# Spectral layer, mixing stage: weights in 1 KB pieces, 64-column stationary blocks built by three engines, loop unrolled

## The chip, the cores and the metric

The kernel runs on one core of a Trainium2 chip. Its engines are TensorE (PE, with the weight load PEld listed apart), VectorE (DVE), ScalarE (ACT), GpSimd (POOL) and the sync engine (SP), which here only issues DMAs. The metric is the device time of one execution in microseconds (us), lower is better.

## What is computed

x has 8 images of 256 x 256 pixels with 64 channels, float32. One layer normalizes x by groups of two channels (32 groups), and runs a spectral convolution beside a 64 x 64 linear map:

```
x_ft = rfft2(group_norm(x))                       # per image and channel
out0 = einsum('nixy,xyio->noxy', x_ft[:, :, :32, :32], W0)     # W0, W1: 32 x 32 x 64 x 64 complex
out1 = einsum('nixy,xyio->noxy', x_ft[:, :, 224:, :32], W1)
y = irfft2(out_ft)                                # out0, out1 placed in it, the rest is zero
return x + silu(y + group_norm(x) @ res_w + res_b)
```

The einsum over i is the **mixing stage**: for each of 64 x 32 frequencies (64 kept rows kh, 32 kept columns kw) a complex 64 x 64 matrix of its own is applied to 8 images. The matrices are 67 MB in all and each is used once.

## The kernel before

All data is float32. The program has three stages, each engine's order is written out by hand, and semaphores tie the engines together.

**Stage 1** (forward transform, to about 476 us) reads x once, into a ring of eight 16 KB-per-partition slots, from the queue of SP (`load_duos`, 1 KB pieces). PE does `along_w` (line 645), then `turn` (661), and `along_h` (674), whose 16 calls per image are interleaved, two at a time, with `along_w` of the next image. DVE measures the group statistics (473) and ends with the scales of an image, ACT copies PSUM out and writes `spectrum` (384, 386). `along_h` leaves a spectrum whose partition axis is (parity of kw, channel): 2 x 64.

**Mixing stage** (about 476 to 698 us), 64 steps, one per row kh. Step s of a turn of eight uses ring slot s, so eight steps' weights can be in the ring. A step is:

- SP: `load_weights`, two DMAs of 512 KB (line 258), once the step eight before it is done (`mix_done`). A partition is (parity of kw, channel i) and holds 16 pieces of 512 bytes, the (o, real/imaginary) row of one channel.
- DVE: `combine`, four small operations for each half of the partitions (559 to 562, for two special rows 553 to 556), writes the step's stationary operands into `blocks`: for 16 pairs of frequencies and two parts v a 128 x 32 matrix, 32 columns = 2 frequencies x 8 images x 2, with zeros off the diagonal. The zeros are set once by a memset (544). `blocks` has four buffers.
- PE: 32 matmuls of 128 x 32 stationary by 128 x 64 moving, four groups g of 32 output partitions (line 715), in a loop of eight turns.
- ACT: every two steps `mix_copy` copies a PSUM bank (409) and stores it to the tensor `mixed_modes` in HBM (413, 256 KB).

PE's records in the trace are two per matmul: 32 matmuls of a step are 64 records of PE and 64 of PEld.

**Stage 3** (inverse transform, from about 714 us to the end) begins when POOL has read the mixed modes back (324), and reads x a second time and writes out. After the last step of mixing, the path to it is the last store, that read-back, POOL's copy (335) and PE's first `along_h_back` (728). GpSimd is otherwise idle; between the stages it only stores the scales to HBM and loads them again (313, 316).

Of the kernel before, what the change touches and what calls it, by code (L numbers as in the profile page):

```python
# [22 lines left out]
N, R, C, MODE = 8, 256, 64, 32  # L23
P = 128
KW, KH = MODE, 2 * MODE
KP = KW // 2
# [32 lines left out]
def constant_table():  # L59

    t = np.zeros((P, T_ALL))
    w = QUAD * (np.arange(P) % C)[:, None] + np.arange(QUAD)[None, :]
    kw = np.arange(KW)
    a = 2 * np.pi * ((w[:, :, None] * kw) % R) / R
    t[:, T_FW:T_GH] = (np.stack([np.cos(a), -np.sin(a)], 2) / R).reshape(P, -1)
    kh = np.concatenate([np.arange(MODE), np.arange(R - MODE, R)])
    q = np.arange(P)
    h = (2 * CHUNK * (q // CHUNK) + DUO * (q % DUOS) + q // DUOS % DUO)[:, None] + np.arange(2)[None, :] * CHUNK
    b = 2 * np.pi * ((h[:, :, None] * np.arange(MODE + 1)) % R) / R
    cos, sin = np.cos(b), np.sin(b)  # L70
# [12 lines left out]
    t[:, T_ID:T_MASK] = np.eye(P)  # L83
    t[:, T_MASK:] = (q[:, None] % C) // (C // GROUPS) == np.arange(GROUPS)
    return t.astype(np.float32)


def spectral_layer(nc, x, w0, w1, res_w, res_b, table, out):
# [9 lines left out]

    w0_rows = w0.rearrange("x (q two) i o r -> (two i) x q (o r)", two=2)
    w1_rows = w1.rearrange("x (q two) i o r -> (two i) x q (o r)", two=2)  # L100
    mixed = nc.dram_tensor("mixed_modes", [KH, P, 4 * C], fp32).ap()
# [4 lines left out]
    with ExitStack() as ctx:  # L106
# [3 lines left out]
        def sem(name):  # L110
# [8 lines left out]
        ones = sb("ones", [P, P])  # L119
        w_lin = sb("w_lin", [C, C])  # L120
        w_quad = sb("w_quad", [P, 2, C])
# [27 lines left out]
        duo_slot = [ring[:, s, :].rearrange("p (s f) -> p s f", f=QUAD * C) for s in range(XSLOTS)]  # L149
        w_slot = [ring[:, s, :].rearrange("p (q o r) -> p q o r", q=KP, r=2) for s in range(XSLOTS)]  # L150
# [39 lines left out]
        w_loaded = [sem(f"w_loaded{s}") for s in range(XSLOTS)]  # L190
        blocks_ready = sem("blocks_ready")
        mix_done = sem("mix_done")
# [26 lines left out]
        def _(sp):  # L219
# [12 lines left out]
            for s in range(4):  # L232
                sp.dma_start(spare[0:1, 4 + s:5 + s], table[0:1, 0:1]).then_inc(mixed_stored[s], 16)
            sp.dma_start(w_lin[:, :], res_w).then_inc(res_loaded, 16)
            for r in range(BAND):
# [73 lines left out]
        def _(pool):  # L309
            pool.memset(ones[:, :], 1.0).then_inc(ones_set, 1)  # L310

            pool.wait_ge(chan_ready, N)
            pool.dma_start(scale_dram, scale_all[0:C, :]).then_inc(scales_stored, 16)
            pool.wait_ge(scales_stored, 16)
# [42 lines left out]
        def _(act):  # L357
# [56 lines left out]

            with act.Fori(0, 8) as it:
                for m in range(4):
                    mix_copy(it, m)

# [33 lines left out]
        def _(dve):  # L452
# [72 lines left out]
            for n in range(N - 1):  # L525
# [17 lines left out]
            dve.wait_ge(turned, FILLS // 2 * N)  # L543
            nc.vector.memset(blocks.rearrange("p b q v k n r -> p (b q v k n r)"), 0.0).then_inc(blocks_cleared, 1)
            dve.wait_ge(spectrum_copied, 4 * N)
            nc.vector.tensor_tensor(spectrum[0:C, 0, 0, 0, :], spectrum[0:C, 0, 0, 0, :], dc_all[0:C, :], ALU.add
                                    ).then_inc(blocks_cleared, 1)
            dve.wait_ge(blocks_cleared, 2)
            def combine(rows, k, sign, out):

                if k == 0 or k == MODE:
                    even = spectrum[rows, k + k - (k > 0), :, :, :]
# [4 lines left out]
                even, odd = spectrum[rows, k, :, :, :], spectrum[rows, MODE - 1 + k, :, :, :]  # L557
                add, sub = (ALU.add, ALU.subtract) if sign > 0 else (ALU.subtract, ALU.add)
# [4 lines left out]

            for it in range(8):
                for s in range(8):
                    dve.wait_ge(mix_done, 8 * it + s + 1)
                    k, sign = (4 * it + s, 1) if s < 4 else (MODE - 4 * it - (s - 4), -1)
# [52 lines left out]
        def _(pe):  # L620
# [44 lines left out]
            def along_h(n, q):  # L665
# [3 lines left out]
                for ri in range(2):  # L669
                    for half in range(2):  # L670
                        for odd in range(2):
                            m = half * 2 * KW + ri * KW + 2 * q + odd
# [28 lines left out]
            for n in range(N):  # L701
                nc.tensor.matmul(psum[0:1, 4, n * C:(n + 1) * C], shift_all[0:C, n:n + 1], w_lin[:, :],
                                 start=True, stop=True).then_inc(shifts_summed, 1)


            with pe.Fori(0, 8) as it:
                for s in range(8):
                    pe.wait_ge(blocks_ready, 8 * it + s + 1)
                    pe.wait_ge(w_loaded[s], 32 * (it + 1))
                    if s % 2 == 0:  # L710
                        pe.wait_ge(mix_banks, 4 * it + s // 2 + 1)
                    for t in range(4):
                        for v in range(2):
                            for g in range(4):
                                ins = nc.tensor.matmul(  # L715
                                    psum[32 * g:32 * (g + 1), s // 2, (4 * (s % 2) + t) * C:(4 * (s % 2) + t + 1) * C],
                                    blocks[:, s % 4, 4 * t + g, v, :, :, :].rearrange("p k n r -> p (k n r)"), w_slot[s][:, 4 * t + g, :, v],
                                    start=v == 0, stop=v == 1)
                    ins.then_inc(mix_done, 1)
# [112 lines left out]
```

## Time and profile before

| | |
|---|---|
| median of 3 runs | 1493.85 us (1493.09 to 1497.48) |
| the profiled execution | 1503.84 us, its span 1502.0 us |
| busy over the span: PE, PEld, DVE, ACT, POOL | 84%, 54%, 74%, 34%, 4% |
| DMA | 490.28 MB, mean 326 GB/s |
| instructions executed | 52,604 |
| mean granted TensorE clock | 0.902 of full speed |

The span is from the first to the last instruction of the profiled execution. Shares are means over three stages with different limits, so the stages have to be read apart. PEclk is the granted clock as a share of 2.4 GHz: 0.50 is 1.2 GHz.

### The profile page before, as it was taken

What the parts mean: (1) busy time and instruction counts of PE and PEld (TensorE: products, weight loads), DVE (VectorE), ACT (ScalarE), POOL (GpSimd) and SP (SyncE); (2) the same over time, 40 slices, a digit from 0 to 9 for tenths busy, and PEclk for the clock granted to TensorE, in tenths of its full rate; (3) what the DMA queues carried; (4) which work ended last, traced back from release to release, by engine and by line L of the source; (5) the groups of instructions that cost most, each with busy time, mean ns of one, the idle gap of its engine ahead of it and who ended that gap; (6) DMA issues with size and microseconds to landing.
All of it is one profiled execution on the core that took longest, in us unless ns stands there. A gap on an engine that the chain in (4) does not pass through costs nothing.

```text
span 1502.0 us, 52604 instructions
## 1 busy us (share of the span) xinstructions
PE 1261.7 (84%) x23602; PEld 815.7 (54%) x23602; DVE 1108.2 (74%) x2347; ACT 510.5 (34%) x716; POOL 54.3 (4%) x58
## 2 busy tenths in 40 slices
PE   4789789789777555553699999999999999999997
PEld 1334334334335544442566667666676766666664
DVE  4888887987986644442078888888888888788886
ACT  1323424424424100000244444444444444444332
POOL 0000000000000000001300100101001010000000
PEclk9999999999999655555799999999999999999999
DMA  9999999989998999999769999999999999999996
GB/s 317 323 319 299 321 295 306 312 284 305 309 290 230 316 311 311 307 309 263 215 209 364 364 388 353 389 368 361 390 347 393 369 366 388 358 358 357 365 372 256
DMA packets 415370, 490.28 MB, mean 326 GB/s; under 512 B 11594, under 2 KB 281930, under 8 KB 415178
## 3 DMA queue, kind: packets, MB, share of 16 engines
q1 hardware_dynamic: 404010, 470.62, 94.5%
q0 software_dynamic: 2464, 8.40, 2.4%
q10 hardware_dynamic: 8704, 8.39, 1.7%
q8 instruction: 158, 2.59, 0.7%
q14 instruction: 34, 0.28, 0.1%
HBM read 344.76 MB, written 142.61 MB: 324 GB/s over the span
## 4 chain that ended last, share of the span: by engine, by line
PE 59%; SPq 11%; DMA 11%; DVE 9%; ACT 6%; issue 3%; POOL 0%; DVEq 0%; ACTq 0%; POOLq 0%
PE psum L741 17%; PE psum L753 15%; PE psum L764 10%; PE psum L728 9%; SPq L258 8%; DMA ring<-x 7%; DVE cells L473 6%; PE psum L645 6%; SPq L225 4%; DMA ring<-w 4%; ACT work L371 3%; PE psum L715 2%; ACT spectrum L384 2%; ACT work L364 1%; DVE early L473 1%
## 5 line engine op out<-in xcount | busy, mean ns | idle before, releaser
L594 DVE TENSOR_TENSOR ring<-psum,ring 128x512 f32<-128x512 f32 x512 | 329.2, 685 | 141.4 <-PE psum L764 135.9
L427 ACT ACTIVATE work<-psum 128x1024 f32<-128x1024 f32 x256 | 248.4, 1023 | 390.5 <-PE psum L753 390.3
L588 DVE STREAM_TRANSPOSE work<-ring 128x2048 f32<-128x2048 f32 x128 | 294.6, 2302 | 57.4 <-PE psum L741 43.4
L645 PE MATMUL psum<-ring,const 64*64 64x512 f32 x2048 | 256.0, 641 | 70.8 <-ACT work L364 39.6
L473 DVE BATCH_NORM_STATS2 cells<-ring 128x6 f32<-128x256 f32 x800 | 263.5, 410 | 67.5 <-DMA ring<-x 67.5
L741 PE MATMUL psum<-work,w_cur 32*64 32x512 f32 x4096 | 268.1, 604 | 1.4 <-issue 0.7
L753 PE MATMUL psum<-const,spectrum 64*128 64x256 f32 x2048 | 250.2, 384 | 0.0
L764 PEld LDWEIGHTS psum<-const,work 64*128 64x128 f32 x4096 | 157.8, 139 | 117.5 <-issue 103.0
L715 PE MATMUL psum<-ring,work 128*32 128x64 f32 x4096 | 118.4, 300 | 104.1 <-DMA ring<-w 93.2
L753 PEld LDWEIGHTS psum<-const,spectrum 64*128 64x128 f32 x2048 | 186.6, 188 | 21.4 <-issue 1.6
L645 PEld LDWEIGHTS psum<-ring,const 64*64 64x64 f32 x2048 | 80.5, 143 | 202.8 <-issue 145.2
L764 PE MATMUL psum<-const,work 64*128 64x64 f32 x4096 | 175.5, 225 | 1.5 <-DVE ring L594 1.5
L715 PEld LDWEIGHTS psum<-ring,work 128*32 128x32 f32 x4096 | 105.4, 162 | 117.0 <-issue 111.5
L728 PE MATMUL psum<-const,work 128*32 128x128 f32 x4096 | 140.1, 280 | 26.7 <-POOL work L335 16.4
L364 ACT COPY work<-psum 128x512 f32<-128x512 f32 x128 | 69.9, 592 | 238.5 <-PE psum L645 238.5
L741 PEld LDWEIGHTS psum<-work,w_cur 32*64 32x64 f32 x4096 | 80.7, 131 | 99.6 <-issue 87.7
L728 PEld LDWEIGHTS psum<-const,work 128*32 128x32 f32 x4096 | 108.1, 111 | 36.3 <-issue 28.6
L559 DVE TENSOR_TENSOR work<-spectrum 64x128 f32<-64x128 f32 x124 | 35.7, 288 | 96.0 <-PE psum L715 94.7
L434 ACT COPY spectrum<-psum 128x512 f32<-128x512 f32 x128 | 75.1, 586 | 73.5 <-PE psum L728 73.3
L674 PEld LDWEIGHTS psum<-const,work 128*64 128x64 f32 x2048 | 65.0, 137 | 47.3 <-issue 45.6
L409 ACT COPY work<-psum 128x512 f32<-128x512 f32 x32 | 18.8, 586 | 205.5 <-PE psum L715 205.5
L473 DVE BATCH_NORM_STATS2 early<-ring 128x6 f32<-128x256 f32 x224 | 73.8, 410 | 10.8 <-DMA ring<-x 10.8
(60 smaller groups left out, 494.0 us busy)
## 6 DMA issues: line engine op xcount, KB each, us to landing
ring<-x SPq DMA_DIRECT2D x256, 512.0 KB, 8.5
ring<-x SPq DMA_DIRECT2D x128, 1024.0 KB, 9.9
out<-ring SPq DMA_DIRECT2D x128, 1024.0 KB, 7.4
ring<-w SPq DMA_DIRECT2D x128, 512.0 KB, 7.5
mixed_modes<-work ACTq DMA_DIRECT2D x32, 256.0 KB
work<-mixed_modes POOLq DMA_DIRECT2D x16, 512.0 KB, 9.8
const<-table SPq DMA_DIRECT2D x1, 722.0 KB, 4.4
spare<-table SPq DMA_DIRECT2D x4, 0.0 KB
```

The costliest lines, as they stand in the source:

```text
L258: sp.dma_start(ring[:, s, part * CELL // 2:(part + 1) * CELL // 2].rearrange("p (a q f) -> p a q f", a=1, f=2 * C), rows[:, ds(4 * it + s ...
L364: nc.scalar.copy(rows_w[:, :, HALF * k:HALF * (k + 1)], psum[:, k % 2, :].rearrange("p (h c) -> p c h", c=C)).then_inc(rows_w_copied, 1)
L427: nc.scalar.activation(tail_cell[u % 2][:, :, i:i + 3:2, :].rearrange("p m r q -> p r m q"), psum[:, 2 * i:2 * i + 2, :].rearrange("p r (m ...
L473: ins = nc.vector.bn_stats(target[:, g, :], rows[:, :, :, 2 * g:2 * g + 2])
L588: nc.vector.transpose(xt[u % 2], x_flat[u % USLOTS]).then_inc(xt_ready, 1)
L594: ins = nc.vector.tensor_tensor(row, psum[:, bank, :], row, ALU.add)
L645: ins = nc.tensor.matmul(psum[C * g:C * (g + 1), r, :], fw[rows, j, :], duo_slot[(2 * two + g) % XSLOTS][rows, :, C * j:C * (j + 1)], star ...
L715: ins = nc.tensor.matmul(psum[32 * g:32 * (g + 1), s // 2, (4 * (s % 2) + t) * C:(4 * (s % 2) + t + 1) * C], blocks[:, s % 4, 4 * t + g, v ...
L728: ins = nc.tensor.matmul(psum[at:at + 32, bank, i * P:(i + 1) * P], of[:, PIECE * u + i, :], eh[:, ri, half * P:(half + 1) * P], start=Tru ...
L741: ins = nc.tensor.matmul(psum[C * g:C * (g + 1), i, :], w_cur[32 * r:32 * (r + 1), cur, a, :], xt_cell[u % 2][32 * r:32 * (r + 1), :, g, : ...
L753: ins = nc.tensor.matmul(psum[:, PAIRS.index(r), 256 * sub:256 * (sub + 1)], rows_back[cur][half, h:h + 2, :], ew[half, :], start=False, s ...
L764: ins = nc.tensor.transpose(psum[:, banks[g], m * C:(m + 1) * C], tail[u % 2][rows, cols:cols + P], ident[rows, rows])
```

## The change

It regroups the mixing stage by four frequencies and 32 pairs of channels instead of two frequencies and 64 channels. A partition of the weights is now (kw mod 4, pair of channels); the two channels of a pair lie side by side in HBM, so a piece is 1 KB and there are half as many. The sum over the two channels of a pair is now an accumulation over two matmuls (e). The stationary block is 128 x 64 (4 frequencies x 8 images x 2), there are two groups of 64 output partitions instead of four of 32, and still 32 matmuls a step.

```diff
-    w0_rows = w0.rearrange("x (q two) i o r -> (two i) x q (o r)", two=2)
+    w0_rows = w0.rearrange("x (q f) (i two) o r -> (f i) x q (two o r)", f=4, two=2)
-        blocks = work[:, 0, 0:4 * KP * 2 * 2 * N * 2].rearrange(
-            "p (b q v k n r) -> p b q v k n r", b=4, q=KP, v=2, k=2, n=N)
+        blocks = work[:, 0, :].rearrange("p (b q v f n r) -> p b q v f n r", b=4, q=KP, v=2, f=4, n=N)
+        zed = work[:, 1, 4 * 2 * 4 * C:4 * 2 * 4 * C + 2 * 4 * KP * N].rearrange(
+            "p (b q v n r) -> p b q v n r", b=2, q=KP, v=2, n=N)
 (SP, load_weights)
-                                     "p (a q f) -> p a q f", a=1, f=2 * C),
-                                 rows[:, ds(4 * it + s % 4, 1), part * KP // 2:(part + 1) * KP // 2, :]
+                                     "p (a q f) -> p a q f", a=1, f=4 * C),
+                                 rows[:, ds(4 * it + s % 4, 1), part * GK // 2:(part + 1) * GK // 2, :]
 (POOL)
+            pool.wait_ge(turned, FILLS // 2 * N)
+            nc.gpsimd.memset(blocks[:, 2:4].rearrange("p b q v f n r -> p (b q v f n r)"), 0.0).then_inc(blocks_cleared, 1)
             pool.wait_ge(chan_ready, N)
-            pool.dma_start(scale_dram, scale_all[0:C, :]).then_inc(scales_stored, 16)
+            for e in range(2):
+                pool.dma_start(scale_dram.rearrange("(g e) n -> e g n", e=2)[e], scale_all[0:GROUPS, :]).then_inc(scales_stored, 16)
...
+            pool.wait_ge(blocks_cleared, 3)
+            for i in range(KH):
+                pool.wait_ge(z_ready, i + 1)
+                pool.wait_ge(mix_done, i + 1)
+                nc.gpsimd.tensor_copy(blocks[96:128, i % 4, :, :, 3], zed[96:128, i % 2]).then_inc(pool_blocks, 1)
 (ACT)
-            with act.Fori(0, 8) as it:
-                for m in range(4):
-                    mix_copy(it, m)
+            act.wait_ge(blocks_cleared, 3)
+            for i in range(KH):
+                act.wait_ge(z_ready, i + 1)
+                act.wait_ge(mix_done, i + 1)
+                nc.scalar.copy(blocks[32:64, i % 4, :, :, 1], zed[32:64, i % 2])
+                nc.scalar.copy(blocks[64:96, i % 4, :, :, 2], zed[64:96, i % 2]).then_inc(act_blocks, 1)
+                if i % 2 and i >= 5:
+                    mix_copy((i - 5) // 8, (i - 5) // 2 % 4)
+            mix_copy(7, 2)
+            mix_copy(7, 3)
 (DVE)
-                    dve.wait_ge(mix_done, 8 * it + s + 1)
-                    for half in range(2):
-                        rows = slice(C * half, C * (half + 1))
-                        ins = combine(rows, k, sign, blocks[rows, s % 4, :, :, half, :, :])
-                    ins.then_inc(blocks_ready, 1)
+                if i >= 2:
+                    dve.wait_ge(act_blocks, i - 1)
+                    dve.wait_ge(pool_blocks, i - 1)
+                    dve.wait_ge(dve_blocks, i - 1)
+                combine(k, sign, zed[:, i % 2]).then_inc(z_ready, 1)
+                dve.wait_ge(z_ready, i + 1)
+                dve.wait_ge(mix_done, i + 1)
+                nc.vector.tensor_scalar(blocks[0:32, i % 4, :, :, 0], zed[0:32, i % 2], 1.0, None, ALU.mult
+                                        ).then_inc(dve_blocks, 1)
 (PE, along_h of stage 1)
-                        for odd in range(2):
+                        for f in range(4):
-                            ins = nc.tensor.matmul(psum[odd * C:(odd + 1) * C, 4 + q // 4, at:at + WAVES],
-                                                   rows_h[:, m, :], gh[:, half, ri, :],
+                            ins = nc.tensor.matmul(psum[32 * f:32 * (f + 1), 4 + q // 4, at:at + WAVES],
+                                                   rows_h[:, m, q % 2::2], gh[:, half, ri, :],
 (PE, mixing)
-            with pe.Fori(0, 8) as it:
+            for it in range(8):
...
-                                    psum[32 * g:32 * (g + 1), s // 2, (4 * (s % 2) + t) * C:(4 * (s % 2) + t + 1) * C],
-                                    blocks[:, s % 4, 4 * t + g, v, :, :, :].rearrange("p k n r -> p (k n r)"), w_slot[s][:, 4 * t + g, :, v],
-                                    start=v == 0, stop=v == 1)
+                                        psum[C * g:C * (g + 1), s // 2, (4 * (s % 2) + t) * C:(4 * (s % 2) + t + 1) * C],
+                                        blocks[:, s % 4, 2 * q + e, v, :, :, :].rearrange("p f n r -> p (f n r)"),
+                                        w_slot[s][:, q, e, :, v],
+                                        start=(e, v) == (0, 0), stop=(e, v) == (1, 1))
```

The diagonal of `blocks` now is one strip of 32 partitions per frequency. DVE writes the combined spectrum into a buffer `zed` (two of them), and the four strips are copied from it: strip 0 by DVE, 1 and 2 by ACT, 3 by POOL.

How the instructions stand is shown at three places. First DVE, at the start of the mixing stage. `work` is the buffer in which `blocks` and `zed` lie, and a bracket names the semaphores that a row waits for. Before:

```order
L544 MEMSET work 128x4096 [waits turned]
L546 TENSOR_TENSOR spectrum<-spectrum,dc_all 64x8 [waits spectrum_copied]
L553 TENSOR_SCALAR work<-spectrum 64x16x8 [waits mix_done,blocks_cleared]
L554 TENSOR_SCALAR work<-spectrum 64x16x8
L555 TENSOR_SCALAR work<-spectrum 64x16x8
L556 TENSOR_SCALAR work<-spectrum 64x16x8
```

Now, with the second step behind it:

```order
L565 MEMSET work 128x4096 [waits turned]
L567 TENSOR_TENSOR spectrum<-spectrum,dc_all 32x16 [waits spectrum_copied]
L579 TENSOR_SCALAR work<-spectrum 128x16x8
L597 TENSOR_SCALAR work<-work 32x32x16 [waits mix_done,z_ready]
L582 TENSOR_TENSOR work<-spectrum 128x16x8
L583 TENSOR_TENSOR work<-spectrum 128x16x8
L584 SCALAR_TENSOR_TENSOR work<-spectrum 128x16x8
L585 TENSOR_TENSOR work<-spectrum 128x16x8
L597 TENSOR_SCALAR work<-work 32x32x16 [waits mix_done,z_ready]
L582 TENSOR_TENSOR work<-spectrum 128x16x8 [waits dve_blocks,pool_blocks,act_blocks]
```

A step is four operations over all partitions and one copy, where it was eight over half of them, and `combine` of the step after next waits for all three engines' copies. Then GpSimd, between the scales and the read-back. Now:

```order
L317 MEMSET work 128x4096 [waits turned]
L320 DMA scales<-scale_all 32x8 [waits chan_ready]
L320 DMA scales<-scale_all 32x8
L323 DMA scale_quad<-scales 32x2x8 [waits scales_stored]
L323 DMA scale_quad<-scales 32x2x8 x3
L330 COPY work<-work 32x32x16 [waits mix_done,z_ready,blocks_cleared]
L330 COPY work<-work 32x32x16 [waits mix_done,z_ready] x63
```

Its 64 copies stand where it had nothing, and its first copy comes behind six small DMAs. Last PE, at the end of stage 1 and the beginning of mixing. Before:

```order
L674 MATMUL psum<-const,work 64x65 x104
L702 MATMUL psum<-w_lin,shift_all 1x64 [waits res_loaded,spectrum_copied,chan_ready]
L702 MATMUL psum<-w_lin,shift_all 1x64 x7
L715 MATMUL psum<-ring,work 32x64 [waits w_loaded1,blocks_ready]
L715 MATMUL psum<-ring,work 32x64 x31
```

Now:

```order
L703 MATMUL psum<-const,work 32x65 x208
L732 MATMUL psum<-w_lin,shift_all 1x64 [waits res_loaded,spectrum_copied,chan_ready]
L732 MATMUL psum<-w_lin,shift_all 1x64 x15
L751 MATMUL psum<-ring,work 64x64 [waits pool_blocks,w_loaded1,act_blocks,dve_blocks]
L751 MATMUL psum<-ring,work 64x64 x31
```

`along_h` has twice the matmuls, each with 32 output rows; mixing has as many as before, each with 64.

## Rows read from the trace of the kernel before

**Rows 1.** The page: its 40 slices of 37.5 us.
```profile
PEclk9999999999999655555799999999999999999999
DMA  9999999989998999999769999999999999999996
```

**Rows 2.** Mixing's matmuls, line 715: idle time of PE ended by weights, us, times.
```profile
  DMA ring<-w: 93.2, 49
```

**Rows 3.** Timeline of PE in mixing: start, duration, work, idle before it and releaser.
```profile
476.57 5.01 PE L715 MATMUL psum<-ring,work 128*32 128x64 f32 x192 [0.66 <-DVE work L556]
481.92 1.16 PE L715 MATMUL psum<-ring,work 128*32 128x64 f32 x64 [0.34 <-DVE work L562]
...
509.55 1.37 PE L715 MATMUL psum<-ring,work 128*32 128x64 f32 x64 [2.90 <-DMA ring<-w]
...
696.46 1.93 PE L715 MATMUL psum<-ring,work 128*32 128x64 f32 x64 [1.31 <-DMA ring<-w]
```

**Rows 4.** Stretches: length, busy us (x count) of PE, PEld, DVE, ACT, POOL, PEclk, DMA share, GB/s.
```profile
446.00:451.00 5.00, 4.13 (x20) 1.29 (x24) 5.00 (x17) 1.91 (x6) 0.00 (x0) 0.50 1.18 293
451.00:456.00 5.00, 4.50 (x80) 2.62 (x72) 3.56 (x11) 2.74 (x6) 0.00 (x0) 0.87 1.19 289
...
465.00:470.00 5.00, 3.34 (x106) 3.29 (x106) 3.76 (x16) 0.23 (x1) 0.00 (x0) 1.00 1.15 294
...
480.00:485.00 5.00, 2.88 (x131) 2.23 (x130) 4.87 (x25) 1.17 (x2) 0.00 (x0) 1.00 0.98 278
...
600.00:696.00 96.00, 48.54 (x1600) 42.95 (x1600) 40.87 (x181) 7.03 (x12) 0.00 (x0) 0.50 1.16 308
10.00:25.00 15.00, 10.75 (x80) 3.65 (x84) 7.54 (x24) 2.15 (x4) 0.00 (x0) 1.00 1.10 348
...
446.00:470.00 24.00, 18.35 (x346) 12.52 (x348) 12.85 (x43) 11.73 (x20) 0.00 (x0) 0.87 1.14 290
```

**Rows 5.** DMA issues, ns min/median/max: weights (L258), x (L225), stores of mixed modes (L413).
```profile
L258 SPq DMA_DIRECT2D ring<-w x128: 367/1672/2698, 441.0 to 689.3; - x128
...
L225 SPq DMA_DIRECT2D ring<-x x256: 367/838/3455, 1.2 to 433.2; - x128
...
L413 ACTq DMA_DIRECT2D mixed_modes<-work x32: 383/383/457, 480.9 to 699.2; - x32
```

**Rows 6.** Waits of SP's queue: total us, times, longest.
```profile
SPq L258 <- PE psum L715: 18.6, 17, 10.2
```

**Rows 7.** Timeline of stage 1's loop and its end, PE and PEld.
```profile
93.35 1.15 PE L674 MATMUL psum<-const,work 128*64 128x65 f32 x32
94.58 3.66 PE L645 MATMUL psum<-ring,const 64*64 64x512 f32 x32
98.17 1.15 PE L674 MATMUL psum<-const,work 128*64 128x65 f32 x32
...
467.00 6.29 PE L674 MATMUL psum<-const,work 128*64 128x65 f32 x208
```

**Rows 8.** Groups by line: count, busy us and mean ns of one.
```profile
L559 DVE TENSOR_TENSOR work<-spectrum 64x128 f32<-64x128 f32 x124 | 35.7, 288 | 96.0 <-PE psum L715 94.7
L531 DVE TENSOR_SCALAR cells<-early 128x192 f32<-128x192 f32 x7 | 1.7, 250 | 0.0
L409 ACT COPY work<-psum 128x512 f32<-128x512 f32 x32 | 18.8, 586 | 205.5 <-PE psum L715 205.5
L335 POOL COPY work<-work 128x2048 f32<-128x2048 f32 x8 | 30.6, 3821 | 1.0 <-PE psum L728 0.5
L342 POOL TENSOR_SCALAR w_cur<-w_quad,scale_quad 128x64 f32<-128x64 f32 x16 | 7.0, 442 | 469.0 <-PE psum L741 469.0
```

**Rows 9.** Timeline at the start of mixing: GpSimd and DVE.
```profile
474.00 2.17 POOL L316 DMA_DIRECT2D scale_quad<-scales  x4 [2.70 <-DMA scales<-scale_all]
474.99 0.22 DVE L553 TENSOR_SCALAR work<-spectrum 64x128 f32<-64x128 f32 x1
```

**Rows 10.** The page's DMA queues: instruction loading, packets, MB, share.
```profile
q8 instruction: 158, 2.59, 0.7%
```

More of the change, by code:

```diff
@@ L97, in spectral_layer @@
     out_units = out.rearrange("n (s r) (b j) c -> (r b) (n s) (j c)", r=BAND, j=WIDE)
[L99 to L100 removed]
+    w0_rows = w0.rearrange("x (q f) (i two) o r -> (f i) x q (two o r)", f=4, two=2)
+    w1_rows = w1.rearrange("x (q f) (i two) o r -> (f i) x q (two o r)", f=4, two=2)
     mixed = nc.dram_tensor("mixed_modes", [KH, P, 4 * C], fp32).ap()
@@ L149, in spectral_layer @@
         duo_slot = [ring[:, s, :].rearrange("p (s f) -> p s f", f=QUAD * C) for s in range(XSLOTS)]
-        w_slot = [ring[:, s, :].rearrange("p (q o r) -> p q o r", q=KP, r=2) for s in range(XSLOTS)]
+        w_slot = [ring[:, s, :].rearrange("p (q e o r) -> p q e o r", q=GK, e=2, r=2) for s in range(XSLOTS)]
         rows_w = work[:, 0, :].rearrange("p (c h) -> p c h", c=C)
         rows_h = work[:, 1, :].rearrange("p (m c) -> p m c", c=C)
-        blocks = work[:, 0, 0:4 * KP * 2 * 2 * N * 2].rearrange(
-            "p (b q v k n r) -> p b q v k n r", b=4, q=KP, v=2, k=2, n=N)
+        blocks = work[:, 0, :].rearrange("p (b q v f n r) -> p b q v f n r", b=4, q=KP, v=2, f=4, n=N)
+        zed = work[:, 1, 4 * 2 * 4 * C:4 * 2 * 4 * C + 2 * 4 * KP * N].rearrange(
+            "p (b q v n r) -> p b q v n r", b=2, q=KP, v=2, n=N)
         mix_out = work[:, 1, 0:4 * 2 * 4 * C].rearrange("p (m k f) -> p m k f", m=4, k=2)
@@ L190, in spectral_layer @@
         w_loaded = [sem(f"w_loaded{s}") for s in range(XSLOTS)]
-        blocks_ready = sem("blocks_ready")
+        z_ready = sem("z_ready")
+        dve_blocks = sem("dve_blocks")
+        act_blocks = sem("act_blocks")
+        pool_blocks = sem("pool_blocks")
         mix_done = sem("mix_done")
@@ L543, in _, with combine @@
             dve.wait_ge(turned, FILLS // 2 * N)
-            nc.vector.memset(blocks.rearrange("p b q v k n r -> p (b q v k n r)"), 0.0).then_inc(blocks_cleared, 1)
+            nc.vector.memset(blocks[:, 0:2].rearrange("p b q v f n r -> p (b q v f n r)"), 0.0).then_inc(blocks_cleared, 1)
             dve.wait_ge(spectrum_copied, 4 * N)
-            nc.vector.tensor_tensor(spectrum[0:C, 0, 0, 0, :], spectrum[0:C, 0, 0, 0, :], dc_all[0:C, :], ALU.add
+            nc.vector.tensor_tensor(spectrum[0:GROUPS, 0, 0, 0:2, :], spectrum[0:GROUPS, 0, 0, 0:2, :],
+                                    dc_all[0:GROUPS, :].rearrange("p (a n) -> p a n", a=1).to_broadcast([GROUPS, 2, N]), ALU.add
                                     ).then_inc(blocks_cleared, 1)
-            dve.wait_ge(blocks_cleared, 2)
-            def combine(rows, k, sign, out):
+            dve.wait_ge(blocks_cleared, 3)
+            def combine(k, sign, out):
                 if k == 0 or k == MODE:
-                    even = spectrum[rows, k + k - (k > 0), :, :, :]
+                    even = spectrum[:, k + k - (k > 0), :, :, :]
                     nc.vector.tensor_scalar(out[:, :, 0, :, 0], even[:, 0], 1.0, None, ALU.mult)
@@ L556, in combine @@
                     return nc.vector.tensor_scalar(out[:, :, 1, :, 1], even[:, 0], 1.0, None, ALU.mult)
-                even, odd = spectrum[rows, k, :, :, :], spectrum[rows, MODE - 1 + k, :, :, :]
+                even, odd = spectrum[:, k, :, :, :], spectrum[:, MODE - 1 + k, :, :, :]
                 add, sub = (ALU.add, ALU.subtract) if sign > 0 else (ALU.subtract, ALU.add)
@@ L562, in combine @@
                 return nc.vector.tensor_tensor(out[:, :, 1, :, 1], even[:, 0], odd[:, 1], add)
[L564 to L571 removed]
+            for i in range(KH):
+                it, s = i // 8, i % 8
+                if i >= 2:
+                    dve.wait_ge(act_blocks, i - 1)
+                    dve.wait_ge(pool_blocks, i - 1)
+                    dve.wait_ge(dve_blocks, i - 1)
+                k, sign = (4 * it + s, 1) if s < 4 else (MODE - 4 * it - (s - 4), -1)
+                combine(k, sign, zed[:, i % 2]).then_inc(z_ready, 1)
[3 more added lines that the diff above has]
+                                        ).then_inc(dve_blocks, 1)
+            dve.wait_ge(act_blocks, KH)
+            dve.wait_ge(pool_blocks, KH)
             dve.wait_ge(res_loaded, 96)
@@ L701, in _ @@
             for n in range(N):
-                nc.tensor.matmul(psum[0:1, 4, n * C:(n + 1) * C], shift_all[0:C, n:n + 1], w_lin[:, :],
-                                 start=True, stop=True).then_inc(shifts_summed, 1)
-            with pe.Fori(0, 8) as it:
+                for e in range(2):
+                    ins = nc.tensor.matmul(psum[0:1, 4, n * C:(n + 1) * C], shift_all[0:GROUPS, n:n + 1], w_lin[:, e, :],
+                                           start=e == 0, stop=e == 1)
+                ins.then_inc(shifts_summed, 1)
+            for it in range(8):
                 for s in range(8):
-                    pe.wait_ge(blocks_ready, 8 * it + s + 1)
+                    i = 8 * it + s
+                    pe.wait_ge(dve_blocks, i + 1)
+                    pe.wait_ge(act_blocks, i + 1)
+                    pe.wait_ge(pool_blocks, i + 1)
                     pe.wait_ge(w_loaded[s], 32 * (it + 1))
@@ L712, in _ @@
                     for t in range(4):
-                        for v in range(2):
-                            for g in range(4):
-                                ins = nc.tensor.matmul(
-                                    psum[32 * g:32 * (g + 1), s // 2, (4 * (s % 2) + t) * C:(4 * (s % 2) + t + 1) * C],
-                                    blocks[:, s % 4, 4 * t + g, v, :, :, :].rearrange("p k n r -> p (k n r)"), w_slot[s][:, 4 * t + g, :, v],
-                                    start=v == 0, stop=v == 1)
+                        for e in range(2):
+                            for v in range(2):
+                                for g in range(2):
+                                    q = 2 * t + g
+                                    ins = nc.tensor.matmul(
+                                        psum[C * g:C * (g + 1), s // 2, (4 * (s % 2) + t) * C:(4 * (s % 2) + t + 1) * C],
+                                        blocks[:, s % 4, 2 * q + e, v, :, :, :].rearrange("p f n r -> p (f n r)"),
+                                        w_slot[s][:, q, e, :, v],
+                                        start=(e, v) == (0, 0), stop=(e, v) == (1, 1))
                     ins.then_inc(mix_done, 1)
```

10 lines of the change are left out of this document (5 added, 5 removed).

## The prediction

> **What bounds the kernel now.** I read the 40 slices first. In slices 14 to 18 TensorE is granted 0.5 to 0.6 of its clock while the DMA digit stays at 9 [rows 1]; the stretch 600 to 696 us has PE busy 48.54 of 96 us [rows 4]. Mixing is the stage where PE idles although the DMA engines don't. Mixing's matmuls by line confirm it: PE sat idle 93.2 us, in 49 waits, until weights landed [rows 2]. The timeline of PE gives the pace: step 14 starts at 509.55 us and step 63 at 696.46, so 49 steps take 186.91 us, **3.81 us a step**, of which PE works 1.93 [rows 3]. The DMA share there is 1.16 [rows 4], so the engines are full. SP is no bound by itself: an issue of weights takes 367 ns at least and 1672 in the median [rows 5], the median being about what 512 KB need at the rate below, so I read it as the queue pushing back; and SP waited for a slot only 18.6 us [rows 6]. Mixing is bound by the DMA engines.
>
> Two stretches tell what they can do. At 446 to 470 us only weights move, in 512-byte pieces: 290 GB/s at a share of 1.14. At 10 to 25 us only x moves, in 1 KB pieces of the same DMA size: 348 GB/s at 1.10 [rows 4]. Both are saturated; the piece is what differs.
>
> **The transfers.** A step is 2 x 524,288 bytes = 1.049 MB: 3.62 us at 290 GB/s, 3.01 at 348. Measured is 3.81, so a step's share of the stores (131 KB) costs 0.20 us beside the loads. For the new step I bound the store from both sides: 0.20 as now gives 3.21; its bytes at 348 GB/s in full, 0.38, give 3.39. I take 3.29, a little under the middle. The ring starts with eight steps loaded, so 56 refills count: 56 x (3.81 - 3.29) = **-29.1 us** (bounds -33.6 and -23.5). SP still issues two DMAs a step, 0.73 us at the least of them.
>
> The Trainium skill, "DMA: Bandwidth & Descriptors", Specifications, calls 512 bytes enough for line rate. By that rule the pieces would gain nothing and 1498 us would come out; the two stretches speak against it, 290 against 348 GB/s. The same page, "Why small descriptors are slow", gives each packet about 3 cycles beside one per 32 bytes: by that the rate would rise by 38/35 = 1.086, to 315 GB/s as an estimate, a step would be 3.53 us and the transfers would gain 16 us, not 29.
>
> **PE.** The new matmul (128 x 64 stationary, 64 moving, two groups) has a near twin in stage 1, `along_h` with 65 moving columns: 208 records in 6.29 us, 30.2 ns each [rows 7], at full clock (465 to 470 us [rows 4]). 64 records are then 1.94 us; from a burst of 32 in 1.15 us, with its tail, about 2.1. The present form took 1.16 us for a step at 481.92 us, at full clock [rows 4], and 1.93 at half [rows 3], x1.66. So the new step is about 2.05 us at full clock and 3.4 (x1.66) to 4.1 (x2) at half. Full clock fits well into 3.29, half clock doesn't. Which will be granted? Now PE works half the time at 0.50 and stays there. At half clock the new PE would be busy nearly without pause, and in such a stretch, 446 to 456 us, the clock went from 0.50 to 0.87 with PE busy 83% and then 90% [rows 4]. Then it is back at full clock with a step of 2.05 out of 3.29, 62% busy; it may fall again, and climb again as PE fills up. A fall costs little: PE loses 0.1 to 0.8 us a step on the transfers, the ring is eight steps deep, and at full clock PE wins back 1.2 a step. I charge nothing for this in the middle and **+0.8** for the last burst, which nothing hides (2.05 or 3.5 against 1.93).
>
> **Building the blocks.** DVE: four operations over all partitions with the same 128 elements per partition (288 ns [rows 8]) are 1.15 us at most; the copy has 512 elements, 0.3 to 0.65 us from 192 elements in 250 ns: together 1.5 to 1.8. ACT: two copies of 512 at about 586 ns, and half of a `mix_copy` (586 ns and 383 ns for the issue [rows 5]): 1.7 us. POOL: from 2048 elements in 3821 ns and 64 in 442, a copy of 512 is 1.2 us. All stand beside 3.29 us of transfer, and blocks can be built up to four steps ahead, so they cost nothing in steady state. If DVE and POOL never overlapped they would need 2.7 to 3.0 us, still covered.
>
> At the start the cover is absent. PE waits at 476.57 for DVE's first block. POOL's small DMAs end at 476.2 and DVE's first operation starts at 474.99 [rows 9]; one more small DMA (0.54, a quarter of the 2.17) delays POOL, and its first copy ends near 478; ACT's two end near 477.2. PE starts about 1.4 us later, and so does the first refill: **+1.4**. The second memset (as long as DVE's) has POOL's idle time after `turned` as cover. The eight more one-row matmuls lie under the same wait.
>
> **Unrolled code.** 2.59 MB of instructions were loaded [rows 10] for about 45,400 distinct ones (52,604 less seven of the loop's eight turns of 1024 records), 57 bytes each. PE's unrolled loop adds those 7 x 1024 records, 0.41 MB, 1.2 us of full DMA engines: **+1.2**. `along_h` adds 4096, 0.23 MB, 0.7 us over stage 1, of which I charge **+0.4**.
>
> **along_h.** It gets 64 records a burst for 32, but four groups at once for two. A step's 64 such records of mixing took 1.16 us at full clock [rows 3], the present burst of 32 takes 1.15 [rows 7]. I take nothing. This rests on a strided stationary operand (every second channel) loading as fast as a dense one, which no row shows.
>
> Sum: -29.1 + 0.8 + 1.4 + 1.2 + 0.4 = **-25.3 us**. What follows mixing is released by its last step and moves up as a whole. The profiled execution would go from 1503.84 to 1478.5; it stands 0.67% above the median of the runs, 1493.85, from which I take off the same: **1468 us**. With the bounds of the transfer and the small terms: 1460 to 1477.
>
> **Rivals.**
> 1. *Half clock holds PE.* For it: all of mixing after 520 us is at 0.50. Against: that was with PE half idle, and full stretches got the clock back. At 3.4 to 4.1 us a step PE takes the bound: 56 x (3.4 - 3.81) = -23 to 56 x 0.29 = +16, with +4 of small terms 1475 to 1514; the middle, 3.75, gives 1494.
> 2. *The blocks come late.* POOL's time for a copy by 16-element runs, and DVE and POOL in each other's way, are unmeasured. `combine` waits for all three copies of two steps before, so a slow POOL sets the pace directly. At 3.5 to 3.8 a step: 1480 to 1497. It decides only from 3.3 us of POOL, or of POOL and DVE in turn, against the 2.7 to 3.0 worked out. The Trainium skill, "SBUF — State Buffer", "Reading the diagram", has DVE and GpSimd exclude one another on a shared port for the whole instruction; that would add the two times, as in that sum.
> 3. *Pieces gain less.* The two stretches may differ for another reason than the piece, such as where it lies in HBM. Between no gain and 60% of the 29 us the total is 1480 to 1498. The point from which it shows is a refilled step of 3.45 us. By the packet rule above it would be 1482.
> 4. *Slower: along_h loads its strided operand slowly.* Stage 1's loop is PE after PE without a gap there (93.35 + 1.15, then 3.66, 98.17 [rows 7]), 8 bursts for each of 7 images. If 64 records cost 30 ns each for 15, a burst is longer by 0.95 us, 56 of them by 53 us: 1493.85 - 25.3 + 53 = 1521. It decides (no gain left) from 0.45 us more a burst, 22 ns a record.
>
> **Chances.** Forecast 0.61; rival 1 0.12 (half of it faster than before); rival 2 0.08; rival 3 0.10; rival 4 0.05; better than 1460 (stores cheap and no small terms) 0.04. Within 0.3% (4.5 us) is what a measurement of this kernel can't tell from no change. Faster: 0.61 + 0.04 + 0.06 + 0.07 + 0.08 = 0.86; same 0.05; slower 0.09. The range 1458 to 1489 takes in the forecast, most of rivals 2 and 3 and a part of rival 1, 0.8 in all.
>
> **What would show it.** Right: starts of PE's bursts 3.2 to 3.4 us apart with waits for the weights, 340 to 350 GB/s in the stage, about 25 us fewer from PE's first mixing matmul to its last, DVE, ACT and POOL idle for PE's steps. PEclk in the stage between 0.5 and 1, with bursts of 2.05 or 3.4 to 4.1 us. Wrong: PE busy over 95% at 0.50 (rival 1); PE waiting for POOL, ACT or DVE (rival 2); waits for weights at 3.5 us or more (rival 3); bursts of `along_h` well over 1.2 us at full clock (rival 4). The first matmul of mixing should come near 478 us; much later means that stage 1 or the start lost time.

## The result and the profile after

The changed kernel takes **1481.44 us** (median of 4 runs, 1478.32 to 1482.21) against 1495.65 for the kernel before (4 runs): the ratio is 0.9893, interval 0.9861 to 0.9925, that is 11 to 21 us faster. A second set of runs (below) gives 0.9877 (0.9855 to 0.9898). Predicted were 25.3 us. The profiled execution took 1478.32 us; its span is 25.5 us shorter than that of before, but 6.0 us of these lie in stage 3 and 5.2 us in stage 1 before its last calls of `along_h`, which the change hardly touches, and the profiled execution of before stood 8 us above its median. The span difference is therefore no proof of the predicted sum; the stages have to be compared.

The page, with the slices that answer to [rows 1] and the instruction queue that answers to [rows 10]:

```profile
span 1476.5 us, 56792 instructions
PE   5788889779787766764899999999999999999997
PEclk9999999999998999998999999999999999999999
DMA  9999999999995999996589999999999999999996
q8 instruction: 202, 3.31, 0.9%
```

The half clock of mixing is gone: the slices that stood at 5 are at 8 and 9. The stretches of the changed kernel (columns as in [rows 4]):

```profile
478.00:680.60 202.60, 141.77 (x4092) 137.40 (x4089) 106.59 (x314) 95.27 (x157) 55.00 (x63) 0.92 1.02 343
...
585.00:650.00 65.00, 45.70 (x1282) 44.32 (x1284) 32.75 (x102) 30.50 (x50) 17.33 (x20) 0.89 1.09 363
...
670.00:680.00 10.00, 8.43 (x274) 8.19 (x271) 6.33 (x9) 2.63 (x5) 0.87 (x1) 1.00 0.37 129
```

363 GB/s where it was 308, at 0.89 to 0.92 of the clock. But look at the last stretch: the DMA engines are down to a share of 0.37 and PE still works for 10 us. PE is behind the transfers. Its timeline (answers to [rows 3]):

```profile
477.50 8.64 PE L751 MATMUL psum<-ring,work 128*64 128x64 f32 x245 [0.57 <-ACT work L434]
486.74 3.90 PE L751 MATMUL psum<-ring,work 128*64 128x64 f32 x126 [0.60 <-issue]
493.54 5.46 PE L751 MATMUL psum<-ring,work 128*64 128x64 f32 x126 [2.90 <-issue]
500.25 3.91 PE L751 MATMUL psum<-ring,work 128*64 128x64 f32 x126 [1.25 <-issue]
...
597.84 3.90 PE L751 MATMUL psum<-ring,work 128*64 128x64 f32 x126 [0.91 <-issue]
604.28 3.90 PE L751 MATMUL psum<-ring,work 128*64 128x64 f32 x126 [2.54 <-issue]
...
649.35 3.91 PE L751 MATMUL psum<-ring,work 128*64 128x64 f32 x126 [0.90 <-issue]
...
674.23 6.36 PE L751 MATMUL psum<-ring,work 128*64 128x64 f32 x196 [1.57 <-issue]
```

Not one wait for weights: of the stage's 61.4 us of idle PE, 58.2 are put down to "issue" and 3.2 to ACT. PE runs a burst of 126 records, then idles, and again. All 4096 records of the stage are in the trace, so a burst is a little less than two steps (128 records), and the pauses fall inside steps, each time two records earlier. Where weights are awaited the pauses stand between steps, as in [rows 3]. After a burst of 5.46 us the pause is 0.9 to 1.5 us, after one of 3.90 it is 1.9 to 3.0, so that a burst with its pause takes 5.8 to 6.9 us whichever it is. The slower bursts are those at a lower clock (the mean granted clock is 0.69 from 547.14 to 552.60 us, and 1.00 from 533.31 to 537.20).

From 500.25 to 649.35 us are 23 bursts, which is 45.3 steps: **3.29 us a step**. But 1,127 records lie before the burst at 533.31, so step 18 starts about 0.8 us into it, 56.6 us after the first, where before it took 48.5 (525.02). From first to last the stage takes 203.1 us (680.59 - 477.50) against 221.8 (698.39 - 476.57), 18.7 less.

The instruction queue is the hint: 3.31 MB in 202 loads are 16.4 KB each, and a burst is 126 records of PE, 126 of PEld and the waits of two steps, which comes to about 256 instructions. SP, which hardly waited for PE before [rows 6], now does:

```profile
SPq L262 <- PE psum L751: 90.1, 48, 22.9
```

The new operations by line (answers to [rows 8]), and stage 1's end (answers to [rows 7]):

```profile
L330 POOL COPY work<-work 32x512 f32<-32x512 f32 x64 | 56.9, 889 | 144.3 <-PE psum L751 135.6 <-DVE spectrum L567 5.2 <-DVE work L585 3.4
L433 ACT COPY work<-work 32x512 f32<-32x512 f32 x64 | 39.5, 618 | 100.0 <-PE psum L751 86.6 <-ACT work L423 10.5 <-DVE work L585 1.7
L597 DVE TENSOR_SCALAR work<-work 32x512 f32<-32x512 f32 x64 | 26.7, 418 | 92.2 <-PE psum L751 91.9
```

```profile
448.02 1.12 PE L703 MATMUL psum<-const,work 128*32 128x65 f32 x64
...
461.85 1.04 PE L703 MATMUL psum<-const,work 128*32 128x65 f32 x57
464.50 3.69 PE L703 MATMUL psum<-const,work 128*32 128x65 f32 x128 [1.61 <-issue]
468.50 2.71 PE L703 MATMUL psum<-const,work 128*32 128x65 f32 x128 [0.31 <-issue]
471.97 1.68 PE L703 MATMUL psum<-const,work 128*32 128x65 f32 x103 [0.75 <-issue]
...
465.00:470.00 5.00, 4.69 (x176) 4.48 (x172) 3.56 (x3) 2.39 (x6) 2.65 (x5) 0.50 0.05 9
```

The three copying engines wait for PE, not PE for them. A burst of `along_h` costs 1.12 us for 64 records (1.15 for 32 before). But the last calls, which stand alone, now take 11.80 us (461.85 to 473.65) against 6.29 [rows 7], with three pauses in them. From pause to pause there are exactly 128 records, with those of PEld 256 instructions. The run of 128 at 464.50 goes at 28.8 ns a record, the last at 16.3: from 465 to 470 us the granted clock is 0.50 (the last row, with columns as in [rows 4]).

### The profile page after: what moved, and what is told of

Read it like the earlier page. It is cut to its first block, busy times and chain, and to the rows that moved or that the text cites. A ratio compares the mean times of both kernels' runs of the same rounds, so it can differ in the third digit from the quotient of the medians.

```text
span 1476.5 us, 56792 instructions
## 1 busy us (share of the span) xinstructions
PE 1283.5 (87%) x25666; PEld 846.8 (57%) x25666; DVE 1098.4 (74%) x2155; ACT 589.9 (40%) x844; POOL 115.2 (8%) x124
## 3 DMA queue, kind: packets, MB, share of 16 engines
q8 instruction: 202, 3.31, 0.9%
## 4 chain that ended last, share of the span: by engine, by line
PE 61%; issue 5%; DMA 1%; ACT 0%; POOL 0%; DVE 0%; DVEq 0%; ACTq 0%; POOLq 0%
PE psum L778 17%; PE psum L790 15%; PE psum L801 10%; PE psum L751 10%; PE psum L765 9%; DMA work<-mixed_modes 0%; POOL work L349 0%; DVE ring L623 0%; DMA mixed_modes<-work 0%; ACT work L434 0%; ACT work L423 0%; ACT work L448 0%; ACT L448 0%; ACT work L433 0%; POOL work L338 0%
## 5 line engine op out<-in xcount | busy, mean ns | idle before, releaser
L674 PE MATMUL psum<-ring,const 64*64 64x512 f32 x2048 | 253.0, 635 | 64.9 <-ACT work L378 33.5
L751 PE MATMUL psum<-ring,work 128*64 128x64 f32 x4096 | 142.3, 234 | 61.4 <-issue 58.2
L751 PEld LDWEIGHTS psum<-ring,work 128*64 128x64 f32 x4096 | 137.9, 149 | 65.8 <-issue 65.7
L378 ACT COPY work<-psum 128x512 f32<-128x512 f32 x128 | 69.9, 592 | 232.4 <-PE psum L674 232.4
L765 PE MATMUL psum<-const,work 128*32 128x128 f32 x4096 | 140.4, 281 | 20.3 <-POOL work L349 14.7
L765 PEld LDWEIGHTS psum<-const,work 128*32 128x32 f32 x4096 | 109.2, 112 | 29.1 <-issue 21.6
L597 DVE TENSOR_SCALAR work<-work 32x512 f32<-32x512 f32 x64 | 26.7, 418 | 92.2 <-PE psum L751 91.9
L703 PEld LDWEIGHTS psum<-const,work 128*32 128x32 f32 x4096 | 64.2, 113 | 51.3 <-issue 49.7
L703 PE MATMUL psum<-const,work 128*32 128x65 f32 x4096 | 75.7, 226 | 4.4 <-issue 3.3
```

The lines of the kernel that those rows point to most:

```text
L674: ins = nc.tensor.matmul(psum[C * g:C * (g + 1), r, :], fw[rows, j, :], duo_slot[(2 * two + g) % XSLOTS][rows, :, C * j:C * (j + 1)], star ...
L703: ins = nc.tensor.matmul(psum[32 * f:32 * (f + 1), 4 + q // 4, at:at + WAVES], rows_h[:, m, q % 2::2], gh[:, half, ri, :], start=(half, ri ...
L751: ins = nc.tensor.matmul(psum[C * g:C * (g + 1), s // 2, (4 * (s % 2) + t) * C:(4 * (s % 2) + t + 1) * C], blocks[:, s % 4, 2 * q + e, v, ...
L765: ins = nc.tensor.matmul(psum[at:at + 32, bank, i * P:(i + 1) * P], of[:, PIECE * u + i, :], eh[:, ri, half * P:(half + 1) * P], start=Tru ...
```

## The experiments

Theory F: unrolled code arrives in blocks of 16 KB, the loads stand in line with the weights, and PE waits for them. Theory D: the weights alone set the pace. "Mixing" below is from PE's first to its last matmul of the stage. The runs were on several chips, each beside the kernel before, so the ratios are what compares best.

| kernel | median us | ratio to before | mixing us |
|---|---|---|---|
| changed | 1481.44 | 0.9893 (0.9861 to 0.9925) | 203.1 |
| rolled | 1473.91 | 0.9837 (0.9809 to 0.9864) | 193.7 |
| rolled, 512-byte pieces | 1501.4 | 1.0024 (1.0001 to 1.0047) | 223.2 |
| before, 1 KB pieces | 1466.55 | 0.9789 (0.9754 to 0.9824) | 191.9 |
| before, unrolled | 1516.0 | 1.0113 (1.0077 to 1.015) | 231.8 |
| rolled, old along_h | 1469.01 | 0.9798 (0.9755 to 0.984) | 193.5 |
| changed, half of the weights | 1433.56 (one) | | 157.2 |
| rolled, turns of 16 steps | 1499.3 | 0.9996 (0.9973 to 1.002) | 220.2 |

**Rolled.**

```diff
-            for it in range(8):
+            with pe.Fori(0, 8) as it:
```

> The changed kernel with PE's mixing loop as a loop of eight turns again, all else as changed. Theory F (code loading): in the changed kernel PE works in bursts of two steps (126 records of PE and 126 of PEld), then idles for 'issue', and a burst with its gap takes 6.4 us whether the burst takes 3.90 or 5.45; two steps are one loaded block of instructions (3.31 MB in 202 loads is 16.4 KB each), and such a load stands in line with the weights. Rolled, the pairs and their gaps vanish, the first 14 steps take 31 to 35 us instead of 42.8, PE waits for weights, from first to last mixing matmul 184 to 189 us instead of 203.1, total 1463 to 1468. Theory D (weights): the pairs come from how weights land at 363 GB/s, and the DMA engines set the pace: 201 to 204 us, total 1479 to 1481.

```profile
502.12 20.22 PE L751 MATMUL psum<-ring,work 128*64 128x64 f32 x662 [1.27 <-issue]
523.84 2.09 PE L751 MATMUL psum<-ring,work 128*64 128x64 f32 x64 [1.51 <-ACT work L434]
...
671.23 2.10 PE L751 MATMUL psum<-ring,work 128*64 128x64 f32 x64 [0.96 <-DMA ring<-w]
```

The pauses remain in the first turn only, while its code is loaded; from 502.12 PE runs ten steps without one, then single steps with waits for weights. The rows name ACT (L434) about as often as the weights, but ACT is not what PE waits for: when PE starts step 26 at 550.48, 30 of ACT's blocks are done, three more than the step needs, and the copy that has just ended belongs to a later one. Step 18 starts 44.2 us after the first instead of 56.6; the later pitch is 3.28 us (523.84 to 671.23, 45 steps), as in the changed kernel. So the whole loss of the unrolled form, 12.4 us, is made before step 18, where the weights already lie in the ring, and 3.0 us of it come back by the end. Mixing takes 193.7 us, which speaks for Theory F, though it missed the 184 to 189 forecast, since the first turn still pays. The median of 1473.91 is above the 1463 to 1468 forecast too; about 5 us of that are `along_h`, below.

**Rolled, 512-byte pieces.**

```diff
-    w0_rows = w0.rearrange("x (q f) (i two) o r -> (f i) x q (two o r)", f=4, two=2)
+    w0_rows = w0.rearrange("x (q two) i o r -> (two i) x q (o r)", two=2)
```

and the same for w1, with the slices of `load_weights` to match.

> As the run before, but the weights in the old 512-byte pieces (the old view of w0 and w1), so the weights stand in the wrong places of the ring and the output is not the reference's. If the size of the piece is what pays (both theories): mixing 215 to 222 us, 3.8 us a step, 308 to 312 GB/s, total 1494 to 1500. If the gain came from elsewhere (full clock, blocks built by three engines): near the run before, at most 5 us above it.

```profile
600.00:655.00 55.00, 33.63 (x958) 31.83 (x958) 23.81 (x74) 22.57 (x38) 12.36 (x15) 0.94 1.17 309
```

309 GB/s again, 29.5 us more mixing than with 1 KB (223.2 - 193.7), at the higher clock of 0.94. Mixing and total came out just above the forecast ranges (215 to 222, 1494 to 1500). All of the gain is the piece; against the 221.8 us of the kernel before, clock and three engines give nothing. Both views have a DMA read the same contiguous 512 KB of HBM (one row, 16 of its 32 columns kw), so the place in HBM, which the prediction's third rival names, is not what differs.

**Before, 1 KB pieces.** The reverse of that diff in the kernel before.

> The kernel before with the new view of w0 and w1 alone: 1 KB pieces, everything else old, PE's loop of eight turns included; the weights stand in the wrong places, so the output is not the reference's. Theory F: nothing but the piece is needed, mixing 184 to 190 us, total 1462 to 1468, below the changed kernel. Theory D: as the changed kernel, 200 to 204 us and 1478 to 1482. Bursts 1.16 us at full and 1.93 us at half clock either way.

```profile
470.50 1.18 PE L715 MATMUL psum<-ring,work 128*32 128x64 f32 x64 [0.59 <-DVE work L556]
...
657.55 1.93 PE L715 MATMUL psum<-ring,work 128*32 128x64 f32 x64 [1.62 <-DMA ring<-w]
660.45 1.93 PE L715 MATMUL psum<-ring,work 128*32 128x64 f32 x64 [0.96 <-DMA ring<-w]
```

Mixing takes 191.9 us, and the total is 32 us less than before: more than the changed kernel's whole gain, and more than the 25.3 us predicted for it. Mixing is a little above the 184 to 190 forecast, with pauses in the first turn here too. PE is at half clock in it (0.50 in the stretch 600 to 655 us) and the later pitch is 3.26 us a step, so half clock costs it nothing there.

**Before, unrolled.** The first diff reversed in the kernel before.

> The kernel before with PE's mixing loop unrolled, nothing else. Theory F: pairs of steps with 'issue' gaps appear, the first 14 steps take 40 to 45 us instead of 33.0, and if a load of code behind 512-byte pieces takes 7 us or more per two steps, mixing is 228 to 240 us, total 1500 to 1515. Theory D: only the bytes of the code, 1.2 us: 221 to 224 us, 1494 to 1498.

```profile
522.11 3.57 PE L715 MATMUL psum<-ring,work 128*32 128x64 f32 x128 [2.67 <-issue]
528.30 1.34 PE L715 MATMUL psum<-ring,work 128*32 128x64 f32 x64 [2.62 <-DVE work L562]
...
687.80 1.93 PE L715 MATMUL psum<-ring,work 128*32 128x64 f32 x64 [1.14 <-issue]
691.10 1.46 PE L715 MATMUL psum<-ring,work 128*32 128x64 f32 x43 [1.37 <-DMA ring<-w]
693.24 0.86 PE L715 MATMUL psum<-ring,work 128*32 128x64 f32 x21 [0.68 <-issue]
696.33 1.93 PE L715 MATMUL psum<-ring,work 128*32 128x64 f32 x64 [2.23 <-DVE work L562]
699.56 1.46 PE L715 MATMUL psum<-ring,work 128*32 128x64 f32 x42 [1.29 <-DMA ring<-w]
702.52 0.86 PE L715 MATMUL psum<-ring,work 128*32 128x64 f32 x22 [1.50 <-issue]
```

Here waits of both kinds stand side by side. Every second step is cut by a pause, and the cut moves by one record a time: 43 + 21, 42 + 22. A cut that slides through the steps is bound to a place in the code, not to data. Unrolling alone costs 9.9 us of mixing (231.8 against 221.8). Little of it is lost at the start, unlike in the changed kernel: step 16 starts at 522.11, 43.3 us after the first (40.8 before), and step 18 at 528.30, 49.5 (48.5 before). From there to step 63 (708.08) a step takes 4.00 us instead of 3.81, since pauses for code stand beside the waits for weights; from 600 to 655 us the DMA engines move 295 GB/s where it was 307. Mixing lies in the range of Theory F, the total of 1516.0 just above it. The medians differ by 17 us (12 to 22 by the interval); what lies between that and the 10 us of mixing was not found.

**Changed, half of the weights.**

```diff
-                    sp.dma_start(ring[:, s, part * CELL // 2:(part + 1) * CELL // 2].rearrange(
+                    sp.dma_start(ring[:, s, part * CELL // 2:part * CELL // 2 + CELL // 4].rearrange(
```

> The changed kernel, unrolled, with each weight DMA cut to half its bytes (half of each step's weights is not loaded, so the output is not the reference's). If loads of code stand in line behind queued weights, the line is shorter and the pause after two steps shrinks from 2.5 us to 0.5 to 1.2: two steps take 4.4 to 5.1 us, mixing 145 to 165 us. If a load of code has a time of its own, whatever else the DMA engines do, two steps stay at 6.4 us and mixing at 200 us or more. If no code is waited for at all: 2.05 us a step, 130 us.

```profile
524.94 3.90 PE L751 MATMUL psum<-ring,work 128*64 128x64 f32 x126 [0.52 <-issue]
529.40 3.90 PE L751 MATMUL psum<-ring,work 128*64 128x64 f32 x126 [0.56 <-issue]
534.21 3.90 PE L751 MATMUL psum<-ring,work 128*64 128x64 f32 x126 [0.90 <-issue]
...
500.00:560.00 60.00, 51.41 (x1624) 49.89 (x1621) 42.18 (x129) 39.05 (x64) 22.29 (x26) 0.97 0.89 279
```

The same code and the same bursts of 3.90 us, but up to 560 us the pause behind one is 0.4 to 0.9 us (one is 2.7) where it was 1.9 to 3.0. So the pause is not a fixed time of the load: it shrinks with the weights under way. It is no simple measure of the traffic, though: from 560 to 630 us most pauses are 0.8 to 2.0 us, at 264 GB/s. That a load stands in line behind queued weights fits this; how it is queued no run shows. Mixing takes 157.2 us, in the 145 to 165 of Theory F. This is a single execution, read by its trace.

**Rolled, turns of 16 steps.**

```diff
-            with pe.Fori(0, 8) as it:
-                for s in range(8):
-                    i = 8 * it + s
+            with pe.Fori(0, 4) as two:
+                for s16 in range(16):
+                    i = 16 * two + s16
+                    s, turn_of = s16 % 8, s16 // 8
```

> The rolled kernel with four turns of 16 steps instead of eight of 8, so that a turn's code is twice as long (about 128 KB). If code once loaded stays where PE reads it even at this length: bursts of two steps with pauses over the first 16 steps instead of 8, mixing 196 to 201 us, total 1475 to 1480, a few us above the rolled kernel. If it doesn't fit: pairs and pauses through the whole stage, mixing 202 to 205 us, total as the changed kernel.

```profile
531.76 1.30 PE L752 MATMUL psum<-ring,work 128*64 128x64 f32 x36 [1.06 <-issue]
540.20 8.64 PE L752 MATMUL psum<-ring,work 128*64 128x64 f32 x241 [7.14 <-issue]
549.99 3.95 PE L752 MATMUL psum<-ring,work 128*64 128x64 f32 x125 [1.16 <-issue]
556.48 5.40 PE L752 MATMUL psum<-ring,work 128*64 128x64 f32 x124 [2.54 <-issue]
```

It doesn't fit, and it is worse than either forecast: there are pauses throughout, and one of 7.1 to 7.5 us at each jump back. It loads 3.41 MB, more than the unrolled form (3.31; rolled 2.85). Mixing takes 220.2 us, and all of the gain is lost. It is a loop too, so the pauses belong to code that has to be loaded and not to the absence of a loop. A turn of 16 steps is 16 x 128 = 2048 instructions of PE and PEld and its waits, a turn of 8 steps is half. The Trainium skill, "Advanced Engine Details and Errata", ISA Cache, gives TensorE 128 KB in lines of 256 instructions, which the longer turn just exceeds. The two runs agree with it.

**Rolled, old along_h.** `for odd in range(2)` with the old operands in `along_h`.

> The rolled kernel of the first run, with along_h in its old form (two groups of 64 output rows, half the matmuls); the spectrum then lies in the wrong places, so the output is not the reference's. Theory: the 13 calls of along_h at the end of stage 1, which run alone, take 11.5 us in the rolled kernel and 11.8 in the changed one instead of 6.29, since twice the code has to be loaded there and TensorE falls to 0.50 of its clock in a pause; the bursts inside stage 1's loop cost the same as before. Then 6.3 us there, mixing unchanged at 192 to 196 us, total 4 to 7 us below the rolled kernel, 1467 to 1470. Rival: the pauses belong to the place (loads of code behind the first weights) and not to along_h's size: 10 us or more stay, total within 2 us of the rolled kernel.

```profile
465.75 6.29 PE L703 MATMUL psum<-const,work 128*64 128x65 f32 x208
```

6.29 us again, without a pause, where the rolled kernel takes 11.53 (464.12 to 475.65 us). Mixing is the same (193.5 against 193.7). The median is 4.9 us below the rolled kernel's; the intervals of the two ratios overlap, so it is the traces that show the about 5 us of the doubled `along_h`.

**The two forms once more,** on one chip.

> The changed kernel once more, unaltered, on one chip with its rolled form, to put their distance on a firmer base. From the runs so far: 0.989 to 0.990 of the kernel before.

> The rolled kernel once more beside it. If loads of code cost the changed kernel what the traces show (203.1 against 193.7 us of mixing), it is 6 to 10 us below the changed kernel, 0.983 to 0.985 of the kernel before; if the distance of the first runs came from the chip, within 3 us.

1482.42 us (1476.37 to 1484.89) and 0.9877 of before for the changed kernel, 1473.43 (1472.43 to 1474.95) and 0.9817 (0.9795 to 0.984) for the rolled one: 9.0 us apart, as their mixing stages are (202.2 and 193.4 in these traces, 203.1 and 193.7 in the first). Both ratios came out a little better than forecast. The rolled form is the best complete kernel here.

## Why the prediction was right and where it wasn't

The time lay within the range and the direction was right; the gain was 0.56 and 0.69 of the predicted 25.3 us (14.2 and 17.5 by the two sets of runs). But 1481 lies outside the 1460 to 1477 of the prediction's own sum. It lies where the range had been widened for rivals, and none of those came true, so that the range held is in part luck. By the prediction's terms:

| term | predicted | in the traces |
|---|---|---|
| mixing, first to last matmul | -27.1 (-29.1 + 0.8 + 1.2) | -18.7 (203.1 against 221.8) |
| start of mixing behind along_h | +1.4 | +0.6 (3.85 against 3.28 us) |
| along_h | +0.4 | +5.5 (11.80 against 6.29) |
| from the last matmul to line 765 | 0 | -1.7 (14.7 against 16.4) |
| sum | -25.3 | -14.3 |

The sum comes close to the 14.2 us of the medians, but the spans of these two traces differ by 25.5: the rest is 5.2 us before the last calls of `along_h` and 6.0 us in stage 3. The start of those calls lies anywhere from 461.0 to 469.4 us in the traces of this case, with the old `along_h` and with the new, so the 5.2 us are scatter and not an effect of the change.

- **What bounds the kernel: right.** With 1 KB pieces alone, nothing else changed, 32 us go.
- **The transfers: right.** 3.29 us a refilled step were forecast; where PE does wait for weights it is 3.28 (rolled) and 3.26 (the kernel before with 1 KB pieces). The forecast mixing of 194.7 us is about what the rolled form takes, 193.7. In the changed kernel the pitch is 3.29 too, but the sign that the prediction named for it, waits for weights, is missing. The 363 GB/s of the stage are also well above the 315 that the prediction worked out by packets.
- **PE: right.** 126 records, almost two steps, take 3.90 us at full clock (2 x 2.05 forecast) and the clock came back, 0.89 to 0.92 over the stage. Half clock did not hold it. Bursts that ran in part at the lower clock take 5.46 us, and the pause behind them is shorter by as much, so they cost nothing.
- **Building the blocks: right.** DVE takes 0.42 us for its copy, ACT 0.62, POOL 0.89 (1.2 forecast). Of the three, PE's waits name only ACT, twice and for 3.2 us together. The first operation of `combine` takes 0.69 us beside the POOL copy where the others take 0.27, but it is covered.
- **The start of mixing: near, for another reason.** POOL's small DMAs were to delay its first copy. The late end of `along_h` covered them (they end at 470.70), and PE started 0.2 us behind POOL's first copy (475.89 to 477.29).
- **Unrolled code: wrong, and this is the step that failed.** The text charged "1.2 us of full DMA engines", the bytes of the code. The cost is not the bytes but the wait: a block for almost every two steps, with up to 3.0 us of pause, while PE has eight steps of weights before it at the start and could run at 2.05 us a step. Rolled against unrolled it is 9 us. The kernel before has the same pauses in the first turn of its loop, and its trace showed one (a burst of 126 records after 2.92 us of "issue" at 486.54 us), which I didn't follow up.
- **along_h: wrong in size, for the same reason.** Its bursts do cost the same (1.12 us), and a strided stationary operand loads as fast as a dense one here. But the stretch where 13 calls follow one another is cut by code blocks: its pauses are 2.7 us together, and behind the first of them the clock is at 0.50. It cost 5.5 us instead of 0.4.

The Trainium skill, "Runtime: NRT & Kernel Launch", Instruction fetch mechanics, has code come in blocks of 256 instructions with a crossing "mostly hidden". The block size agrees with the trace; the crossing is not hidden here, at 0.6 to 3.0 us each in the changed kernel's mixing.

**Open.** It is not shown why the pitch of the unrolled kernel in steady state (3.29 us) is just that of the weights. PE never waits for them there, yet it is no slower than the rolled form; SP waits for PE, and code and weights share the DMA engines, so each may be setting the other's pace. No run separates them. It also stays open why unrolling the kernel before costs its time in steady state (4.00 against 3.81 us a step) and the changed kernel at the start.

## What to carry to other kernels

Price unrolled code by waits, not bytes: where an engine gets through a block of instructions faster than one can be loaded, each block is a pause, and the pause was longer with more transfers under way. Look in the profile for "issue" pauses at equal counts of instructions; if the count slides against the loop's steps, it is code. A loop whose body fits stays loaded after its first turn, and one that is just too long was worse than none here (0.9996 of the kernel before against 0.9893).

## What was unexpected of the hardware

- Behind a burst of 3.90 us a load of code kept TensorE waiting 0.4 to 0.9 us at a DMA share of 0.89 and 279 GB/s (half of the weights, 500 to 560 us, but for one pause of 2.7), and 1.9 to 3.0 us at 1.09 and 364 GB/s (changed kernel, 500 to 660 us).
- A TensorE loop of about 1,024 instructions a turn was loaded once; one of about 2,048 and its waits was loaded anew in every turn (2.85 against 3.41 MB of instructions in all), with a pause of 7.1 to 7.5 us at the jump.
- Pieces of 1 KB against 512 bytes: 363 against 309 GB/s with the stores beside them, 17% more, and 366 against 307 in the kernel before (600 to 655 us), 19%.
